# One-hot matrices of an edge group made by eight per-partition-scalar comparisons instead of one comparison of two tensors

## The chip, the cores and the metric

One core of a Trainium2 chip runs the program, alone on the chip. The time is the device time of one execution in microseconds (us), given as the median of three runs. The profile comes from one more execution, recorded by the hardware profiler.

## What is computed

A graph with 6,250 nodes of 256 features and 200,000 edges, sorted by their destination, goes through two layers. Cut to what matters:

```python
h = maximum(layernorm(x), 0)
agg = segment_sum(h[src], dst, 6250)                 # layer 1: one sum per node
x = x + relu((h * (1 + eps) + agg) @ W1 + b1) @ W2 + b2
h = maximum(layernorm(x), 0)
hx = einsum('ni,rio->rno', h, Wrel)                  # 8 edge types, one matrix each
agg = segment_sum(hx[edge_type, src], dst, 6250)     # layer 2: per node, by type
x = x + agg * 0.5**0.5 + bias + (h @ Wloop) * 0.5**0.5
```

The two segment sums are what nearly all of the work is for. Edges with small destinations are many per node ("hot"), since the destinations are drawn from a squared uniform variable.

## The kernel before, in words

The edges are cut into 196 groups of 8 tiles (`KT = 8`) of 128 edges. Layer 1 treats the first 98 groups (hot) by counting and the other 98 by gathering; layer 2 treats the first 22 by counting and the other 174 by gathering. In what follows the groups treated by gathering, 98 and then 174 of them, are simply called groups; the last of each layer has 3 tiles.

**Gathering.** For each tile of a group GpSimd (POOL) issues one indirect DMA (line 779). It reads 128 row numbers out of SBUF (`src_idx`) and fetches 128 rows of 256 floats from HBM into one of three buffers (`rows`, `SLOTS = 3`). Before the first tile of a group it waits until TensorE has finished the group three before. A group has 8 such issues, back to back.

**One-hots.** TensorE sums the rows of a tile by destination with matmuls against a one-hot matrix: 128 edges on the partitions, a window of destinations on the columns, 1.0 where the edge's offset in the window is the column's number. VectorE (DVE) makes the eight matrices of a group ahead of time into one of two buffers (`onehot[:, g % 2]`): in layer 1 with 80 columns (`group_one_hots`, line 1348, from `local`), in layer 2 with 128 columns (`typed_one_hots`, line 1358, from `typed`, which carries the edge type as well). `iota_p` holds 0 to 127 on every partition. The waits ahead of it are for the buffer's former reader; `s_onehot` tells TensorE that a group's matrices are there. In layer 1 the matrices of the next group are made at the third of the eight slots of a round (`q == 2`), in layer 2 at the first, behind the result of a final tile (`finish`, line 1502).

**Scatter.** TensorE waits for a group's rows and one-hots and issues two matmuls a tile (line 1714 in layer 1, line 1783 in layer 2; an f32 matmul shows as two records). VectorE adds the PSUM result to the sums: line 1372, once per group, in layer 1; line 1482 (`add_bin`), once per bin of one to eight tiles, in layer 2.

**Counting.** For the hot edges VectorE makes e_keys with one comparison against a scalar per partition (f16, 490 columns at line 1266 in layer 1, 1568 at line 1273 in layer 2), ScalarE makes e_node, TensorE multiplies them (lines 1665 and 1658) and VectorE adds the counts up (lines 1291 and 1308). TensorE later multiplies the counts with the node features (lines 1680 and 1695). This work is laid out ahead of time over slots of the same rounds, by a table of costs, so that it runs beside the gathering.

**Order.** Each engine's order is written out by hand, round by round, a round being one group with eight slots. Layer 1 ends when every node's second-layer input has been stored, and only then do the gathers of layer 2 start. In layer 2 a final tile (128 nodes, lines 1811 and 1822, 32 + 4 records) is done at the end of a round when all its sums are in.

The whole list of ident and other constants is made at the start; line 1041 among them makes the identity matrix: `nc.vector.tensor_scalar(ident[:], iota_p[:], part_f[:], None, ALU.is_equal)`.

Of the kernel before, what the change touches and what calls it, by code (L numbers as in the profile page):

```python
# [7 lines left out]
ALU = mybir.AluOpType  # L8
# [92 lines left out]
def gnn_program(nc, x, src, dst, edge_type, W1, b1, W2, b2, eps, Wrel, rel_bias, Wloop, out):  # L101
# [3 lines left out]
    P = 128  # L105
    C = D // P
    KT = 8
# [10 lines left out]
    W = 80  # L118
# [224 lines left out]
    with ExitStack() as ctx:  # L343
        def sb(name, shape, dt=F32):
            return ctx.enter_context(nc.sbuf_tensor(name, shape, dt))

        def sem(name):
            return ctx.enter_context(nc.semaphore(name))
# [5 lines left out]
        onehot = sb("onehot", [P, 2, KT, P])  # L354
# [5 lines left out]
        local = sb("local", [P, NR, KT])  # L360
        typed = sb("typed", [P, NG, KT])
# [10 lines left out]
        iota_p = sb("iota_p", [P, P])  # L372
# [154 lines left out]
        s_onehot = sem("s_onehot")  # L527
# [493 lines left out]
        def _(dve):  # L1021
# [323 lines left out]
            def group_one_hots(g):  # L1345
                if g >= 2:
                    dve.wait_ge(s_group, g - 1)
                nc.vector.tensor_tensor(
                    onehot[:, g % 2, :, 0:W], iota_p[:, 0:W].unsqueeze(1).broadcast_to([P, KT, W]),
                    local[:, g].unsqueeze(2).broadcast_to([P, KT, W]), ALU.is_equal).then_inc(s_onehot, 1)  # L1350

            def typed_one_hots(g):
                seq = NR + g - HG1
                if seq - 2 >= NR:
                    dve.wait_ge(s_bin, first_bin[g - 1])
                else:
                    dve.wait_ge(s_group, seq - 1)
                nc.vector.tensor_tensor(  # L1358
                    onehot[:, seq % 2], iota_p[:].unsqueeze(1).broadcast_to([P, KT, P]),
                    typed[:, g].unsqueeze(2).broadcast_to([P, KT, P]), ALU.is_equal).then_inc(s_onehot, 1)  # L1360

            def add_group(seq, zeroed):
                at = dve.value_load(ring_i[0:1, HG + seq:HG + seq + 1], min_val=0, max_val=RING - 1)
# [70 lines left out]
            for r in range(ROUNDS):  # L1434
                now = number[plan[r]] if r in plan else None
                was = number[plan[r - 1]] if r - 1 in plan else None
                g = r - PRE
                for q in range(KT):
# [13 lines left out]
                    if q == 2 and -1 <= g and g + 1 < NR:  # L1452
                        group_one_hots(g + 1)
                    if q == 2 and g + 1 == NR:
                        typed_one_hots(HG1)
# [49 lines left out]
            for r in range(ROUNDS1):  # L1505
                g = HG1 + r
                for q in range(KT):
                    s = LATE + KT * r + q
                    for n in bins_after(r, q):
                        add_bin(n)  # L1510
                    if q == 0 and r - 1 in finals:
                        finish(final_no[finals[r - 1]])
                    if q == 0:
                        if r in finals and finals[r] and finals[r] * P % RING == 0:
                            join_edge(finals[r], first_bin[min(g, NG)])
                        if g + 1 < NG:
                            typed_one_hots(g + 1)
                    for i in range(supers_by(s - 1), supers_by(s)):
                        add_front(i - NSUP, r > JOIN or r == JOIN and q > 1)
                    if q == 1 and r == JOIN:  # L1520
                        join_front(first_bin[g], supers_by(s) - NSUP)
                    n, t = evacuated_by(s - 1), made_by(s - 1)
                    while n < evacuated_by(s) or t < made_by(s):
                        if n < evacuated_by(s):
                            evacuate(n)
                            n += 1
                        if t < made_by(s):
                            make(t)
                            t += 1
# [393 lines left out]
```

## Time and profile before

| | |
|---|---|
| three runs | 2957.11 us median (2953.43 to 2959.79) |
| profiled execution | 2952.73 us, span 2950.9 us, granted TensorE clock 0.922 of full speed |
| PE (TensorE matmul) | 2445.6 us busy, 83% of the span, 16874 instructions |
| POOL (GpSimd) | 2189.1 us, 74%, 2184 instructions |
| DVE (VectorE) | 1490.6 us, 51%, 3457 instructions |
| ACT (ScalarE) | 812.9 us, 28%, 1701 instructions |
| DMA | 345.70 MB, mean 117 GB/s |

Busy time is time in which an instruction of the engine runs; the time between two instructions is not in it. In the span, layer 1 gathers from 53 us to 1077 us, layer 2 gathers from 1103 us to 2920 us; counting of layer 2 ends near 1764 us. The stretches below are cut at these times, and at 140, 778 and 1572 us.

### The profile page before, as it was taken

How to read it: one execution, taken by the hardware profiler on the slowest of the kernel's cores; microseconds unless marked ns; L12 is line 12 of the kernel's file. 1: busy time of each engine (PE TensorE's matmuls, PEld its weight loads, DVE VectorE, ACT ScalarE, POOL GpSimd, SP SyncE). 2: the span in 40 equal slices, each digit the busy share in tenths (PEclk: the TensorE clock that was granted, in tenths of full speed). 3: DMA queues.
4: the chain of work that ended last, by engine and by line, in shares of the span. 5: the costliest groups of instructions: out<-in, count | busy, mean ns of one | idle time of the engine just before them, and what ended most of it. 6: DMA issues, size and time to landing. Idle time of an engine off the chain costs nothing.

```text
span 2950.9 us, 49491 instructions
## 1 busy us (share of the span) xinstructions
PE 2445.6 (83%) x16874; PEld 2221.3 (75%) x16874; DVE 1490.6 (51%) x3457; ACT 812.9 (28%) x1701; POOL 2189.1 (74%) x2184
## 2 busy tenths in 40 slices
PE   2779899999999977889999997767667878778888
PEld 1568899999998975768888886666666767667777
DVE  7866666665677545554444443222222244444443
ACT  6776655555444222122211100000000000000101
POOL 4577777777777767777777777777777777777774
PEclk8799999999999988999999998888888889998999
DMA  8343444444444436333333333333333433333432
GB/s 247 102 115 112 113 121 124 124 124 120 130 124 125 119 119 209 99 97 104 104 104 102 103 108 107 112 109 110 109 107 111 115 107 111 111 109 113 114 114 77
DMA packets 163598, 345.70 MB, mean 117 GB/s; under 512 B 40011, under 2 KB 93193, under 8 KB 163346
## 3 DMA queue, kind: packets, MB, share of 16 engines
q0 software_dynamic: 104064, 284.04, 34.2%
q1 hardware_dynamic: 58604, 56.08, 6.0%
q8 instruction: 136, 2.23, 0.3%
q10 hardware_dynamic: 678, 2.40, 0.3%
q14 instruction: 116, 0.95, 0.1%
HBM read 315.09 MB, written 27.27 MB: 116 GB/s over the span
## 4 chain that ended last, share of the span: by engine, by line
POOL 34%; PE 13%; issue 11%; DVE 3%; DMA 2%; DVEq 1%; ACT 0%; POOLq 0%; ACTq 0%
POOL rows L779 34%; PE psum L1783 5%; PE psum L1822 5%; PE psum L1695 2%; DMA rows<-h_rows,src_idx 2%; DVE big L1482 1%; PE psum L1658 1%; DVEq L1473 1%; PE psum L1811 1%; DVE big L1308 1%; PE psum L1741 0%; DVE onehot L1358 0%; PE psum L1734 0%; DVE w L1502 0%; DMA rest_rows<-x 0%
## 5 line engine op out<-in xcount | busy, mean ns | idle before, releaser
L779 POOL DMA_INDIRECT rows<-h_rows,src_idx x2166 | 2157.5, 996 | 700.1 <-issue 651.2
L1783 PE MATMUL psum<-onehot,rows 128*128 128x128 f32 x5548 | 857.4, 308 | 340.6 <-DMA rows<-h_rows,src_idx 304.4
L1783 PEld LDWEIGHTS psum<-onehot,rows 128*128 128x128 f32 x5548 | 794.9, 219 | 399.5 <-DMA rows<-h_rows,src_idx 339.9
L1482 DVE TENSOR_TENSOR big<-big,psum 128x256 f32 x792 | 333.0, 420 | 679.8 <-PE psum L1783 558.9
L1714 PE MATMUL psum<-onehot,rows 128*128 128x80 f32 x3116 | 457.4, 272 | 32.5 <-DMA rows<-h_rows,src_idx 32.3
L1714 PEld LDWEIGHTS psum<-onehot,rows 128*128 128x128 f32 x3116 | 436.3, 198 | 55.0 <-DMA rows<-h_rows,src_idx 40.1
L1680 PE MATMUL psum<-big 128*128 128x128 f32 x2744 | 416.1, 280 | 9.3 <-DVE big L1291 9.3
L1680 PEld LDWEIGHTS psum<-big 128*128 128x128 f32 x2744 | 397.6, 195 | 24.0 <-DVE big L1291 8.9
L1822 PE MATMUL psum<-store,big 128*128 128x256 f32 x1568 | 346.4, 379 | 0.0
L1822 PEld LDWEIGHTS psum<-store,big 128*128 128x128 f32 x1568 | 297.9, 190 | 40.5
L1665 PE MATMUL psum<-e_keys,e_node 128*128 128x490 f16 x784 | 279.1, 389 | 52.7 <-DVE e_keys L1266 36.4
L879 ACT ACTIVATE e_far<-iota_h,lows 128x128 f16<-128x128 f16 x960 | 305.9, 390 | 5.6 <-DVE keys L1095 1.0
L1291 DVE TENSOR_TENSOR big<-big,psum 128x490 f32 x314 | 209.1, 666 | 181.1 <-PE psum L1665 111.8
L885 ACT ACTIVATE e_node<-e_far,one 128x512 f16<-128x512 f16 x240 | 173.3, 722 | 440.4 <-PE psum L1658 219.1
L1266 DVE TENSOR_SCALAR e_keys<-iota_h,keys 128x490 f16<-128x490 f16 x784 | 265.7, 370 | 33.7 <-PE psum L1665 32.7
L972 ACT COPY big<-zero 128x2048 f32<-128x2048 f32 x49 | 92.9, 1897 | 566.5 <-PE psum L1822 561.5
L1358 DVE TENSOR_TENSOR onehot<-iota_p,typed 128x1024 f32<-128x1024 f32 x174 | 212.2, 1219 | 0.0
L1658 PE MATMUL psum<-e_keys,e_node 128*128 128x392 f16 x704 | 168.0, 344 | 14.8 <-DVE big L1308 5.1
L1502 DVE SCALAR_TENSOR_TENSOR w<-psum,w 128x256 f32<-128x256 f32 x49 | 20.8, 424 | 313.8 <-PE psum L1822 313.8
L965 ACT COPY bias_r<-psum 128x256 f32<-128x256 f32 x49 | 18.2, 372 | 531.6 <-PE psum L1799 531.6
L1665 PEld LDWEIGHTS psum<-e_keys,e_node 128*128 128x128 f16 x784 | 99.6, 132 | 73.2 <-DVE e_keys L1266 38.8
L1273 DVE TENSOR_SCALAR e_keys<-iota_h,typed 128x1568 f16<-128x1568 f16 x176 | 111.8, 653 | 61.8 <-PE psum L1658 61.4
(172 smaller groups left out, 1551.2 us busy)
## 6 DMA issues: line engine op xcount, KB each, us to landing
rows<-h_rows,src_idx POOLq DMA_INDIRECT x2166
h_rows<-h SPq DMA_DIRECT2D x49, 128.0 KB
rest_rows<-x SPq DMA_DIRECT2D x49, 128.0 KB
w<-rest_rows SPq DMA_DIRECT2D x49, 128.0 KB
rows<-in_x_dram SPq DMA_DIRECT2D x12, 512.0 KB, 9.1
h_rows<-big SPq DMA_DIRECT2D x12, 512.0 KB, 5.3
x_in<-in_x_dram SPq DMA_DIRECT2D x48, 128.0 KB
out_dram<-w SPq DMA_DIRECT2D x48, 128.0 KB
```

The costliest lines, as they stand in the source:

```text
L779: pool.indirect_dma_start(out=rows[:, b, k], out_offset=None, in_=table, in_offset=bass.IndirectOffsetOnAxis(ap=of[:, k:k + 1], axis=0),). ...
L879: last = nc.scalar.activation(e_far[:, k], iota_h[:, 0:P], ACT.Square, bias=lows[:, low + k:low + k + 1])
L1266: nc.vector.tensor_scalar(e_key[:, t % NE], iota_h[:, 0:KEYS], keys[:, t:t + 1], None, ALU.is_equal).then_inc(s_made, 1)
L1291: nc.vector.tensor_tensor(cols, cols, bank[COUNT[n % 2]][:, 0:KEYS].rearrange("p (a w) -> p a w", w=WB), ALU.add).then_inc(s_evac, 1)
L1358: nc.vector.tensor_tensor(onehot[:, seq % 2], iota_p[:].unsqueeze(1).broadcast_to([P, KT, P]), typed[:, g].unsqueeze(2).broadcast_to([P, K ...
L1482: nc.vector.tensor_tensor(cols, cols, bank[bin_bank[n]][:, 0:C * P].rearrange("p (r w) -> p r w", r=C * R), ALU.add).then_inc(s_binned, 1)
L1658: mm = nc.tensor.matmul(bank[COUNT1[b]][:, 0:KB], e_node[:, t // NN % 2, t % NN], e_key1[:, (t - HT) % NE1, b * KB:(b + 1) * KB], start=t ...
L1665: nc.tensor.matmul(bank[COUNT[n % 2]][:, 0:KEYS], e_node[:, t // NN % 2, t % NN], e_key[:, t % NE], start=t == a, stop=t == z - 1).then_in ...
L1680: mm = nc.tensor.matmul(bank[DENSED][:, c * WD:(c + 1) * WD], h[:, a, c * P:(c + 1) * P], cnt[:, i % 2, a], start=a == 0, stop=a == NA - 1)
L1714: mm = nc.tensor.matmul(bank[GATHER[seq % 2]][:, c * W:(c + 1) * W], rows[:, b, k, c * P:(c + 1) * P], onehot[:, seq % 2, k, 0:W], start=k ...
L1783: mm = nc.tensor.matmul(bank[bin_bank[n]][:, c * P:(c + 1) * P], rows[:, b, k, c * P:(c + 1) * P], onehot[:, seq % 2, k], start=first_one, ...
L1822: last = nc.tensor.matmul(bank[FRONT][:, 0:D], of, wrel[:, c, r], start=False, stop=c == C - 1 and r == R - 1)
```

## The change

Each of the two functions issues eight instructions, one per tile, in place of one. The comparison of two SBUF tensors (`iota_p` and the group's offsets, both spread out by broadcasting) becomes a comparison of `iota_p` with one scalar per partition, the tile's column of offsets. Waits, buffers, values and the place in VectorE's order stay; the semaphore is raised by the last of the eight.

```diff
             def group_one_hots(g):
                 if g >= 2:
                     dve.wait_ge(s_group, g - 1)
-                nc.vector.tensor_tensor(
-                    onehot[:, g % 2, :, 0:W], iota_p[:, 0:W].unsqueeze(1).broadcast_to([P, KT, W]),
-                    local[:, g].unsqueeze(2).broadcast_to([P, KT, W]), ALU.is_equal).then_inc(s_onehot, 1)
+                for k in range(KT):
+                    last = nc.vector.tensor_scalar(onehot[:, g % 2, k, 0:W], iota_p[:, 0:W], local[:, g, k:k + 1], None,
+                                                   ALU.is_equal)
+                last.then_inc(s_onehot, 1)
 
             def typed_one_hots(g):
...
-                nc.vector.tensor_tensor(
-                    onehot[:, seq % 2], iota_p[:].unsqueeze(1).broadcast_to([P, KT, P]),
-                    typed[:, g].unsqueeze(2).broadcast_to([P, KT, P]), ALU.is_equal).then_inc(s_onehot, 1)
+                for k in range(KT):
+                    last = nc.vector.tensor_scalar(onehot[:, seq % 2, k], iota_p[:], typed[:, g, k:k + 1], None,
+                                                   ALU.is_equal)
+                last.then_inc(s_onehot, 1)
```

## Rows read from the trace of the kernel before

**Rows 1.** Page, part 4: the chain that ended last, by engine.
```profile
POOL 34%; PE 13%; issue 11%; DVE 3%; DMA 2%; DVEq 1%; ACT 0%; POOLq 0%; ACTq 0%
```

**Rows 2.** Page, part 5: the gathers; busy us, mean ns, idle before and its cause.
```profile
L779 POOL DMA_INDIRECT rows<-h_rows,src_idx x2166 | 2157.5, 996 | 700.1 <-issue 651.2
```

**Rows 3.** Busy time by stretch, line 779 alone: stretch, us, POOL busy (count), clock, DMA.
```profile
53.00:140.00 87.00, 53.13 (x56) 0.69 0.40 111
140.00:778.00 638.00, 486.82 (x497) 0.98 0.42 120
778.00:1078.00 300.00, 223.34 (x228) 0.97 0.43 125
1102.00:1572.00 470.00, 362.41 (x352) 0.94 0.42 120
1572.00:1764.00 192.00, 146.79 (x146) 0.98 0.37 104
1764.00:2921.00 1157.00, 884.97 (x891) 0.88 0.39 111
```

**Rows 4.** Lines 779, 1358 and 1348 by themselves: duration ns min/median/max, first and last start.
```profile
L779 POOL DMA_INDIRECT rows<-h_rows,src_idx x2166: 941/947/2000, 53.4 to 2919.3; - x197
L1358 DVE TENSOR_TENSOR onehot<-iota_p,typed x174: 1210/1218/1285, 1085.3 to 2922.6; 128x1024 f32<-128x1024 f32 x174
L1348 DVE TENSOR_TENSOR onehot<-iota_p,local x98: 802/817/884, 79.2 to 1078.6; 128x640 f32<-128x640 f32 x98
```

**Rows 5.** Timeline, 2599.9 to 2603.6 us: start, duration, engine, line; lines 779 and 1358.
```profile
2599.94 0.94 POOL L779 DMA_INDIRECT rows<-h_rows,src_idx  x1 [0.30 <-issue]
2601.00 1.22 DVE L1358 TENSOR_TENSOR onehot<-iota_p,typed 128x1024 f32<-128x1024 f32 x1
2601.19 1.85 POOL L779 DMA_INDIRECT rows<-h_rows,src_idx  x1 [0.30 <-issue]
2603.34 0.95 POOL L779 DMA_INDIRECT rows<-h_rows,src_idx  x1 [0.30 <-issue]
```

**Rows 6.** Waits of POOL, 778 to 1078, then 1764 to 2921: us, times, longest.
```profile
POOL rows L779 <- PE psum L1714: 8.7, 7, 4.7
...
POOL rows L779 <- PE psum L1783: 3.4, 11, 0.3
```

**Rows 7.** Two comparisons with a scalar per partition, lines 1041 and 1266: ns min/median/max.
```profile
L1041 DVE TENSOR_SCALAR ident<-iota_p,part_f x1: 286/286/286, 5.8 to 5.8; 128x128 f32<-128x128 f32 x1
L1266 DVE TENSOR_SCALAR e_keys<-iota_h,keys x784: 317/345/590, 56.2 to 1006.4; 128x490 f16<-128x490 f16 x196
```

**Rows 8.** Timeline at 56, 106 and 291 us: unbroken runs of line 1266, gathers beside them.
```profile
56.05 0.95 POOL L779 DMA_INDIRECT rows<-h_rows,src_idx  x1 [0.30 <-issue]
56.20 2.15 DVE L1266 TENSOR_SCALAR e_keys<-iota_h,keys 128x490 f16<-128x490 f16 x7
57.30 0.94 POOL L779 DMA_INDIRECT rows<-h_rows,src_idx  x1 [0.30 <-issue]
...
106.89 1.88 DVE L1266 TENSOR_SCALAR e_keys<-iota_h,keys 128x490 f16<-128x490 f16 x7
...
291.39 1.72 POOL L779 DMA_INDIRECT rows<-h_rows,src_idx  x1 [0.30 <-issue]
291.61 1.37 DVE L1266 TENSOR_SCALAR e_keys<-iota_h,keys 128x490 f16<-128x490 f16 x5
```

**Rows 9.** Waits of PE: 140 to 778, 778 to 1091, 1102 to 1572, 1572 to 1764, 1764 to 2921.
```profile
PE psum L1714 <- DMA rows<-h_rows,src_idx: 32.0, 25, 3.5
...
PE psum L1665 <- DVE big L1291: 8.7, 11, 2.1
...
PE psum L1783 <- DMA rows<-h_rows,src_idx: 54.8, 17, 19.4
...
PE psum L1783 <- DMA rows<-h_rows,src_idx: 3.0, 1, 3.0
...
PE psum L1783 <- DMA rows<-h_rows,src_idx: 246.6, 64, 7.0
```

## The prediction, made before the changed kernel ran

> **What bounds the kernel now.** I read the chain that ended last first: POOL has 34% of it, more than twice PE's 13% [rows 1], although PE is busier over the span. So the question is whether the gathers set the pace. The row of line 779 says yes: 2157.5 us in 2166 gathers and 700.1 us of idle before them, 651.2 of it "issue", which waits for nothing [rows 2]. 2166 gathers at 0.996 + 0.30 us are 2807 us of a span of 2951.
>
> Then I looked at what one gather takes. The median is 947 ns, the mean 996, the longest 2000 [rows 2, 4]. The gap lies in single gathers that are held, and the timeline shows by what: a one-hot comparison runs from 2601.00 to 2602.22; the gather that starts at 2601.19 takes 1.85 us instead of 0.95 and ends at 2603.04, 0.82 after the comparison; its neighbours take 0.94 and 0.95 [rows 5]. A gather that started before the comparison is not held. So a gather needs something early in its run (about 0.13 us in, 0.95 - 0.82) that VectorE's comparison of two SBUF tensors keeps from it until it ends.
>
> What this holding costs by stretch is busy time less 0.947 us a gather [rows 3, 4]: 41.2 us in 1764 to 2921 (884.97 - 891 x 0.947), 8.5 in 1572 to 1764, 29.1 in 1102 to 1572, 7.4 in 778 to 1078, 16.2 in 140 to 778, 0.1 before. In the last stretch nothing but line 1358 is left to hold a gather for long, so its price is 41.2 / 111 groups = 0.37 us per one-hot.
>
> Whether a shorter gather shortens the kernel depends on who else is late. In 1764 to 2921 POOL waited for PE never longer than its ordinary 0.30 us [rows 6], and PE waited 246.6 us for rows, 2.2 us a group [rows 9]: bound by POOL. The same holds in 140 to 778 (PE waits 32.0 us for rows) and 1102 to 1572 (54.8, of which one wait of 19.4 is the start of layer 2). In 1572 to 1764 PE waits 3.0 us for rows, and in 778 to 1091 it is VectorE's line 1291 that leads PE's waits, with 8.7 us, while POOL waits 8.7 us for PE [rows 6, 9]: in these two PE sets the pace, and a faster gather only waits.
>
> **What is added.** The new instruction stands in the trace once, word for word: line 1041 compares iota_p, 128 columns, with a scalar per partition, 0.286 us [rows 7]. In an unbroken run the next starts before the last has ended: seven of line 1266 take 1.88 us undisturbed [rows 8] where one takes 0.345 [rows 7], so each further one costs (1.88 - 0.345) / 6 = 0.256, 0.09 less than it lasts. Eight new ones take 0.286 + 7 x 0.197 = 1.67 us. With gathers beside them the same seven took 2.15 [rows 8], 0.27 more; in proportion the eight take 1.67 + 0.24 = 1.91, against 1.22: +0.69 us per group in layer 2. With 80 columns the instruction is a little shorter: 384 columns fewer are 0.40 us from line 1358 to 1348 [rows 4], 1.04 ns a column; 48 columns are 0.05 us at that rate and 0.025 at half of it, so 0.24 to 0.26. I take 0.26, which makes 0.26 + 7 x 0.17 = 1.45, with gathers 1.66, against 0.82: +0.84 us per group in layer 1. VectorE gets 174 x 0.69 + 98 x 0.84 = 202 us on top of 1490; by its share of the span that is no bound, so what counts is who waits behind the one-hots.
>
> **What is removed, and what stays of it.** The two-tensor comparison goes, and the hold of 0.37 us with it. What eight short ones hold instead is bounded by the runs of line 1266. The timeline has 16 unbroken runs of four or more, the first at 56.20, the last at 291.61. In the first the gathers beside it take 0.95 and 0.94: nothing is held, though VectorE is busy without a gap. In the last a gather takes 1.72 [rows 8], 0.77 too long. The other 14 together add some 0.2 us. (0.77 + 0.2) / 16 = 0.06 us per run, which I take; the ends are 0 and the whole chain, which is a rival below.
>
> The Trainium skill ("SBUF — State Buffer", section "SBUF: two separate sides") says that VectorE and GpSimd share one pair of ports, held for a whole instruction by whichever comes first, both against a comparison with two SBUF inputs (where GpSimd reads SBUF) and against a one-input operation in its two-port mode. For the old comparison this trace agrees (1.85 us for 0.95). For the short ones it does not: line 1266 never takes more than 0.590 us beside gathers of 0.947, so it does not wait out a gather. By the rule the change loses; that is the third rival.
>
> **The sum, stretch by stretch.**
> - 1764 to 2921, 111 groups: -41.2 + 111 x 0.06 = -34.5. The later one-hots delay VectorE's add_bin by 0.69 us and with it PE, which waits 2.2 us a group for rows; that covers 0.69 and the 0.31 by which rows come earlier. Without the cover the 0.69 would cost 77. Late next is PE with its final tiles, near the end.
> - 1102 to 1572, 44 groups: -44 x 0.37 + 44 x 0.06 = -13.6; the other 12.8 of its 29.1 belongs to line 1273 and stays. PE's 35 us of waits for rows (54.8 - 19.4) can give that back.
> - 1572 to 1764, 18 groups: no gain, PE bounds. VectorE's 0.69 per group delays counts that PE waits for: 0 to 12 us. A third, 4, since VectorE idles about half the time and works a delay off.
> - 140 to 778, 62 groups: a hold grows with the square of the comparison's length (chance and depth), 0.37 x (0.817 / 1.218)^2 = 0.17; less 0.06 this is -62 x 0.11 = -6.8. PE's 32.0 us of waits cover it.
> - 778 to 1091, 28 groups: no gain; 0.84 per group is 0 to 24 us. PE waited for line 1291 eleven times there [rows 9]; a delay reaches the 2 to 3 us behind a one-hot, a quarter of a round, and I take 5.
> - The tail behind the last one-hot: +0.7.
>
> Together -34.5 - 13.6 + 4 - 6.8 + 5 + 0.7 = -45.2. The profiled execution took 2952.73, so 2907.5; the median of the runs shown is 4.4 above it, so 2912.
>
> **Rivals.**
> 1. *VectorE's delay reaches PE wherever PE bounds.* Both upper ends: 12 + 24 in place of 4 + 5, so -45.2 + 27 = -18: 2939. For it: the counting waits on two PSUM buffers that VectorE empties. Against: VectorE has idle time in both stretches.
> 2. *Slower: the chain shuts the gather out until its end.* The eight follow without a gap, and the gather at 291.39 was held by the run of five for nearly all of it [rows 8]. A gather then waits for the end of a chain of 1.67 us (VectorE not delayed); it comes at any time in the first 1.25 us (0.95 + 0.30), so 1.05 us on average, 0.68 more than now, on 111 + 44 groups: +105; in layer 1 1.45 - 0.63 - 0.17 = 0.65 on 62: +40; with PE's 10, +155: 3112. It decides once the mean hold passes 0.37, about one chain in three shut out. One run in 16 shows it.
> 3. *Slower: the scalar form waits for a whole gather.* Only the 0.30 us between two gathers would be left, for two of the eight at most: four gathers, 5 us a chain, +3.8 a group; after 2.2 us of cover 1.6 a group x 111, and nearly all of it where PE bounds (46 groups x 3.8): about +350, 3300. The stretched 2.15 us for seven speaks against it. This is the rule above.
> 4. *Nothing to measure*: PE's final tiles take back in the last stretch what the gathers give, and the two PE-bound stretches take the rest. For it: PE is busy 83%. About 2955.
>
> **How the numbers follow.** The forecast has 0.66, its own range 2893 to 2930. Rival 1 and mixtures with it up to 2951 have 0.17; rival 4 0.07; rival 2, with milder forms of it, 0.08; rival 3 0.02. A measurement of this kernel tells 0.2%, 5.9 us, from no change. Faster is 0.83 (0.66 + 0.17), same 0.07, slower 0.10. If nothing is held any more and PE loses nothing, the sum is -68 and the time 2889; the range goes from 2888 to 2945, and leaves out slightly under 2 in 10, mostly above.
>
> **What would show it.** Gathers in 1764 to 2921: mean from 0.993 to about 0.955, busy over count. The one-hot lines: 0.29 us each, a group of eight in 1.7 to 2.0. No gather of 1.5 to 2 us beside a one-hot. PE's wait for rows in the last stretch shrinks by some 80 + 35 us and stays above zero; POOL's wait for PE grows in 1572 to 1764. Wrong would be: gathers of 1.5 us or more beside the chains (rival 2), one-hots of 0.5 us and more (rival 3), waits of PE for lines 1291, 1308 or 1482 that grow by more than 20 us in the two PE-bound stretches (rival 1).

## The result, and the profile after

The changed kernel takes 2938.35 us (median of 4 runs, 2930.5 to 2940.05), the kernel before 2955.52 in the same comparison: a ratio of 0.9931 [0.9916, 0.9946]. It is faster, by about 17 us by the medians and 20 by the ratio, where the forecast was 45. The profiled execution took 2930.5 us, the shortest of the four, span 2928.7, against 2952.73 and 2950.9 before: 22.2 us less, and these 22.2 are what the ledger below takes apart.

The page's part 4, the chain that ended last, shows the first surprise beside [rows 1]: POOL's share has grown a little, PE's from 13% to 30%, DVE's from 3% to 11%.

```profile
POOL 37%; PE 30%; issue 15%; DVE 11%; DVEq 3%; DMA 1%; ACT 1%; ACTq 0%
```

The gathers did what was forecast. The windows of line 779, to be held against [rows 3] (stretch, us, POOL busy and count, clock, DMA share, GB/s; the cuts are moved to the same groups):

```profile
143.00:771.00 628.00, 476.81 (x497) 0.98 0.42 122
...
1116.00:1572.00 456.00, 348.93 (x352) 0.96 0.42 124
1572.00:1767.00 195.00, 139.30 (x145) 0.99 0.36 102
1767.00:2888.00 1121.00, 846.59 (x892) 0.91 0.40 115
```

The last line gives 846.59 / 892 = 0.949 us a gather, 0.993 before. The lines by themselves, as in [rows 4] (duration ns min/median/max, first and last start, shapes):

```profile
L779 POOL DMA_INDIRECT rows<-h_rows,src_idx x2166: 940/946/2467, 53.4 to 2886.3; - x197
...
L1349 DVE TENSOR_SCALAR onehot<-iota_p,local x784: 236/252/13016, 79.1 to 1091.7; 128x80 f32<-128x80 f32 x196
...
L1360 DVE TENSOR_SCALAR onehot<-iota_p,typed x1392: 266/279/514, 1097.9 to 2901.0; 128x128 f32<-128x128 f32 x199
```

The medians of the new instructions are 0.252 and 0.279 us, where 0.26 and 0.286 were taken. One figure does not belong: a maximum of 13016 ns for line 1349 (the eight overlap, so a second one, 12885 ns, is held over the same time).

**The ledger.** The same group of edges can be found in both traces by counting gathers, so the difference can be read at any point (us, profiled executions; groups 0 to 97 are layer 1's, 98 to 271 layer 2's; a step is the difference gained or lost since the row above):

| point | before | after | difference so far | this step | forecast |
|---|---|---|---|---|---|
| end of TensorE's scatter, group 96 | 1082.68 | 1082.02 | -0.7 | -0.7 | -1.8 |
| first gather of layer 2 | 1102.63 | 1116.03 | +13.4 | **+14.1** | 0 |
| group 142 starts | 1572.78 | 1572.36 | -0.4 | -13.8 | -13.6 |
| group 160 starts | 1763.99 | 1767.40 | +3.4 | +3.8 | +4 |
| last gather ends | 2920.20 | 2887.25 | -33.0 | -36.4 | -34.5 |
| span ends | 2950.86 | 2928.7 | -22.2 | **+10.8** | +0.7 |

Four terms came out within 2 us. Two places that the sum had at nearly nothing, the seam between the layers and the tail behind the last gather, took 24 us back.

**The seam.** Timeline of the kernel after, from the last gather of layer 1 to the first of layer 2 (start, duration, engine, line, operation, count, idle before):

```profile
1076.71 5.34 POOL L789 MEMSET big<- 128x6272 f32 x1
1077.91 14.07 DVE L1349 TENSOR_SCALAR onehot<-iota_p,local 128x80 f32<-128x80 f32 x8
1081.97 1.82 POOL L790 MEMSET big<- 128x2048 f32 x1
1083.71 7.15 POOL L792 MEMSET big<- 128x8448 f32 x1
...
1094.65 0.69 PE L1725 MATMUL psum<-ident,big 128*128 128x128 f32 x2 [12.63 <-DVE x L1415]
...
1115.97 1.70 DVE L1273 TENSOR_SCALAR e_keys<-iota_h,typed 128x1568 f16<-128x1568 f16 x3
1116.03 2.47 POOL L779 DMA_INDIRECT rows<-h_rows,src_idx  x1 [25.16 <-DMA h_rows<-h]
```

and the same place in the kernel before:

```profile
1077.35 5.35 POOL L789 MEMSET big<- 128x6272 f32 x1
1078.57 0.82 DVE L1348 TENSOR_TENSOR onehot<-iota_p,local 128x640 f32<-128x640 f32 x1
...
1102.63 0.95 POOL L779 DMA_INDIRECT rows<-h_rows,src_idx  x1 [11.11 <-DMA h_rows<-h]
```

As soon as layer 1's gathers are issued, GpSimd clears three buffers for layer 2, 14 us of memsets. The chain of eight for layer 1's last group starts 1.20 us into the first memset and ends at 1091.98, 1.12 us after the third has ended at 1090.86; it takes 14.07 us, 13.016 of them one instruction. VectorE is where the last groups' sums are worked up, so TensorE waits 12.63 us behind it, the last rows of h are stored later, and the first gather of layer 2 comes 13.4 us later. Before, the two-tensor comparison ran at the same place in its ordinary 0.82 us.

**The tail.** Waits of TensorE from 2650 us to just behind the last gather, before (to 2921 us; line, what it waited for: us, times, longest):

```profile
PE psum L1783 <- DMA rows<-h_rows,src_idx: 28.6, 11, 4.3
PE psum L1783 <- DVE big L1482: 12.2, 24, 2.7
```

and after (to 2890 us), all there is:

```profile
PE psum L1785 <- DVE big L1484: 27.7, 33, 1.7
```

TensorE no longer waits for rows there at all. It waits for VectorE's add_bin (line 1484, before 1482), and the timeline shows why:

```profile
2843.26 1.80 DVE L1360 TENSOR_SCALAR onehot<-iota_p,typed 128x128 f32<-128x128 f32 x8
...
2844.90 0.96 DVE L1484 TENSOR_TENSOR big<-big,psum 128x256 f32 x2
2845.36 3.48 PE L1785 MATMUL psum<-onehot,rows 128*128 128x128 f32 x16 [1.71 <-DVE big L1484]
```

The chain for the next group stands in VectorE's order ahead of the add that frees TensorE's PSUM bank. TensorE stands still for 1.71 us, and no slack in its wait for rows is left to pay for it. The matmuls of its last group begin 17.6 us after the last gather has ended, before 7.2 us after it; this is called the lag below. After:

```profile
2886.30 0.95 POOL L779 DMA_INDIRECT rows<-h_rows,src_idx  x1 [0.30 <-issue]
...
2904.82 2.31 PE L1785 MATMUL psum<-onehot,rows 128*128 128x128 f32 x12
```

and before:

```profile
2919.25 0.95 POOL L779 DMA_INDIRECT rows<-h_rows,src_idx  x1 [0.30 <-issue]
...
2927.44 2.31 PE L1783 MATMUL psum<-onehot,rows 128*128 128x128 f32 x12
```

### The profile page after: what moved, and what is told of

It reads as the page before. It is cut to its first block, busy times and chain, and to the rows that moved or that the text cites. A ratio compares the mean times of both kernels' runs of the same rounds, so it can differ in the third digit from the quotient of the medians.

```text
span 2928.7 us, 51395 instructions
## 1 busy us (share of the span) xinstructions
PE 2444.2 (83%) x16874; PEld 2204.8 (75%) x16874; DVE 1641.7 (56%) x5361; ACT 813.2 (28%) x1701; POOL 2112.7 (72%) x2184
## 4 chain that ended last, share of the span: by engine, by line
POOL 37%; PE 30%; issue 15%; DVE 11%; DVEq 3%; DMA 1%; ACT 1%; ACTq 0%
POOL rows L779 37%; PE psum L1824 6%; PE psum L1785 6%; PE psum L1682 5%; PE psum L1697 4%; PE psum L1716 4%; DVE big L1484 2%; DVE onehot L1360 2%; DVE big L1308 2%; DVEq L1475 2%; PE psum L1667 1%; DVE big L1291 1%; DVE onehot L1349 1%; PE psum L1813 1%; DMA rows<-h_rows,src_idx 1%
## 5 line engine op out<-in xcount | busy, mean ns | idle before, releaser
L779 POOL DMA_INDIRECT rows<-h_rows,src_idx x2166 | 2081.1, 961 | 743.9 <-issue 645.9
L1785 PEld LDWEIGHTS psum<-onehot,rows 128*128 128x128 f32 x5548 | 775.8, 213 | 367.9 <-DMA rows<-h_rows,src_idx 243.4
L1716 PEld LDWEIGHTS psum<-onehot,rows 128*128 128x128 f32 x3116 | 436.9, 198 | 45.5 <-DMA rows<-h_rows,src_idx 30.3
L1682 PEld LDWEIGHTS psum<-big 128*128 128x128 f32 x2744 | 398.6, 195 | 24.0 <-DVE big L1291 10.8
L1667 PE MATMUL psum<-e_keys,e_node 128*128 128x490 f16 x784 | 281.8, 392 | 56.4 <-DVE e_keys L1266 38.5
L1360 DVE TENSOR_SCALAR onehot<-iota_p,typed 128x128 f32<-128x128 f32 x1392 | 297.7, 302 | 0.0
L1349 DVE TENSOR_SCALAR onehot<-iota_p,local 128x80 f32<-128x80 f32 x784 | 161.5, 309 | 0.0
```

Source lines behind the costliest of these rows:

```text
L779: pool.indirect_dma_start(out=rows[:, b, k], out_offset=None, in_=table, in_offset=bass.IndirectOffsetOnAxis(ap=of[:, k:k + 1], axis=0),). ...
L1349: last = nc.vector.tensor_scalar(onehot[:, g % 2, k, 0:W], iota_p[:, 0:W], local[:, g, k:k + 1], None, ALU.is_equal)
L1360: last = nc.vector.tensor_scalar(onehot[:, seq % 2, k], iota_p[:], typed[:, g, k:k + 1], None, ALU.is_equal)
L1667: nc.tensor.matmul(bank[COUNT[n % 2]][:, 0:KEYS], e_node[:, t // NN % 2, t % NN], e_key[:, t % NE], start=t == a, stop=t == z - 1).then_in ...
L1682: mm = nc.tensor.matmul(bank[DENSED][:, c * WD:(c + 1) * WD], h[:, a, c * P:(c + 1) * P], cnt[:, i % 2, a], start=a == 0, stop=a == NA - 1)
L1716: mm = nc.tensor.matmul(bank[GATHER[seq % 2]][:, c * W:(c + 1) * W], rows[:, b, k, c * P:(c + 1) * P], onehot[:, seq % 2, k, 0:W], start=k ...
```

## Experiments

Two theories. **S**: the seam's loss is the memsets holding the scalar form (not PE's work, nor the gathers). **T**: the tail's loss is the chain standing ahead of the adds, once TensorE is the late one (not the sheer sum of VectorE's work). The rival to both is that the gain was smaller because VectorE as a whole got 151 us more to do (1490.6 to 1641.7 us busy). Ratios are to the kernel before on the same chip, with 95% intervals; its medians were 2949.95 and 2951.43 in the two comparisons.

**The memsets made to wait until the chains are done (seam_wait).** Changed kernel, plus

```diff
             pool.wait_ge(s_super, NSUP)
+            pool.wait_ge(s_onehot, NR + 1)
             nc.gpsimd.memset(cnt1, 0.0)
```

> The changed kernel, with one wait more on GpSimd: the three memsets between the layers (5.3 + 1.8 + 7.2 us) start only when the first one-hot group of layer 2 has been made. Theory (port): the chain of layer 1's last group, 14.07 us in the changed kernel, was shut out by the memsets; here it takes 1.5 us, the last one-hot of layer 1 and the first of layer 2 are both ordinary, layer 2's first gather starts near 1103 us instead of 1116, and the time falls by 11 to 14 us against the changed kernel, to about 0.989 of the kernel before. Rival (place): the 14 us belong to that place in VectorE's program and have nothing to do with the memsets; the chain still takes 14 us and the time stays at 0.993 or gets worse.

2921.87 us, 0.9898 [0.9882, 0.9913]. Timeline at the seam:

```profile
1082.08 1.45 DVE L1350 TENSOR_SCALAR onehot<-iota_p,local 128x80 f32<-128x80 f32 x8
...
1089.42 1.65 DVE L1361 TENSOR_SCALAR onehot<-iota_p,typed 128x128 f32<-128x128 f32 x8
...
1091.20 5.32 POOL L790 MEMSET big<- 128x6272 f32 x1 [11.07 <-DVE onehot L1361]
...
1098.20 7.14 POOL L793 MEMSET big<- 128x8448 f32 x1
1106.66 2.46 POOL L779 DMA_INDIRECT rows<-h_rows,src_idx  x1 [1.32 <-DMA h_rows<-h]
```

The same eight instructions of layer 1's last group take 1.45 us again. The first gather of layer 2 starts at 1106.7, 9.4 us sooner than in the changed kernel, though not at the 1103 expected. It waits 1.32 us for the last rows of h after the memsets have ended at 1105.3, so it is not the memsets that set this time: layer 1 ended 3.4 us later in this execution. From layer 1's last gather to layer 2's first it is 26.5 us, against 39.3 in the changed kernel and 25.3 before, so nearly all of the loss is back. By the ratios the kernel is 10 us faster than the changed one (17 by the second measurement of that, below), where 11 to 14 were expected. The tail did not move (lag 19.0 us). S holds, and T's place is separate from it.

**Each half of the change alone (layer2_only, layer1_only).** One of the two functions goes back to one comparison of two tensors, `group_one_hots` in layer2_only, `typed_one_hots` in layer1_only, whose edit to the changed kernel is this:

```diff
             def typed_one_hots(g):
...
-                for k in range(KT):
-                    last = nc.vector.tensor_scalar(onehot[:, seq % 2, k], iota_p[:], typed[:, g, k:k + 1], None,
-                                                   ALU.is_equal)
-                last.then_inc(s_onehot, 1)
+                nc.vector.tensor_tensor(
+                    onehot[:, seq % 2], iota_p[:].unsqueeze(1).broadcast_to([P, KT, P]),
+                    typed[:, g].unsqueeze(2).broadcast_to([P, KT, P]), ALU.is_equal).then_inc(s_onehot, 1)
```

> Scalar form in layer 2 alone; layer 1 keeps the comparison of two tensors. Theory (port): no chain of layer 1 meets the memsets, but the first chain of layer 2 (at 1085 us in the kernel before) does, with about 6 us of memset left, of which part is on the path: the time falls by 3 to 13 us against the changed kernel, 0.989 to 0.992 of before. Its gathers from 1764 us on gain 36 us as in the changed kernel, and PE's tail gives back 10. If layer 1's one-hots were worth something by themselves, this kernel would be slower than the changed one.

> Scalar form in layer 1 alone; layer 2 keeps the comparison of two tensors. Theory: the 9 us that the gathers gain by group 72 are lost to PE before layer 1 ends, and the memsets hold the last chain for 14 us, so it is 12 to 14 us slower than before (1.004 to 1.005). Rival (place): if the 14 us have to do with the longer VectorE program as a whole, they are not there with half of it, and the time is that of before or 1 to 2 us under it.

Layer 2 alone: 2924.08 us, 0.9911 [0.9897, 0.9924]. Layer 1 alone: 2966.61 us, 1.0051 [1.0037, 1.0064], slower by 15 us. Timeline at the seam with layer 2 alone:

```profile
1076.08 0.82 DVE L1348 TENSOR_TENSOR onehot<-iota_p,local 128x640 f32<-128x640 f32 x1
...
1077.72 5.34 POOL L789 MEMSET big<- 128x6272 f32 x1
...
1084.72 7.16 POOL L792 MEMSET big<- 128x8448 f32 x1
...
1086.66 6.54 DVE L1359 TENSOR_SCALAR onehot<-iota_p,typed 128x128 f32<-128x128 f32 x8
```

and with layer 1 alone:

```profile
1078.84 5.34 POOL L789 MEMSET big<- 128x6272 f32 x1
1079.99 14.12 DVE L1349 TENSOR_SCALAR onehot<-iota_p,local 128x80 f32<-128x80 f32 x8
```

Whichever chain of the scalar form falls into the memsets is shut out until they end: the first of layer 2 here (6.54 us instead of 1.65; memsets end at 1091.88), the last of layer 1 there (14.12 us). Layer 1's half gives nothing back: its gathers are shorter, TensorE bounds the end of layer 1, and the seam's 14 us are what is left. With layer 1 alone the gathers of the last stretch keep 39.8 us of holding (41.2 before), and the tail's lag is 6.0 us. So the whole gain, and the tail's loss (lag 15.5 us with layer 2 alone), come from layer 2's half.

**The chain spread over four slots, behind the adds (spread).** Changed kernel; in layer 2 two of the eight are made at each of the slots 1 to 4 instead of all at slot 0, and the waits stand ahead of the first two alone:

```diff
-            def typed_one_hots(g):
+            def typed_one_hots(g, a=0, z=KT):
...
-                for k in range(KT):
+                for k in range(a, z):
...
-                last.then_inc(s_onehot, 1)
+                if z == KT:
+                    last.then_inc(s_onehot, 1)
...
-                        if g + 1 < NG:
-                            typed_one_hots(g + 1)
+                    if 1 <= q <= 4 and g + 1 < NG:
+                        typed_one_hots(g + 1, 2 * q - 2, 2 * q)
```

> The changed kernel with layer 2's eight comparisons of a group made two each behind the add_bins of slots 1 to 4 instead of all eight at slot 0, so that VectorE empties PSUM banks before it goes on with one-hots. Theory (bins): the chain of 1.7 us ahead of the first add_bin is what holds PE in the last 30 groups (PE's waits for line 1484 from 2650 us on: 27.7 us); here these fall below 15 us, PE's lag behind the last gather falls from 17.6 us to under 10, and the time falls by 6 to 10 us against the changed kernel (0.990 to 0.991 of before). Rival (PE's own work): from 2650 us on PE is simply full with scatters and final tiles; the lag stays at 15 us or more and the time within 3 us of the changed kernel's.

2908.52 us, 0.9863 [0.9848, 0.9878]. Waits of TensorE from 2650 to 2890 us:

```profile
PE psum L1787 <- DVE big L1486: 15.1, 57, 0.6
PE psum L1787 <- DMA rows<-h_rows,src_idx: 10.8, 10, 3.3
```

and the timeline of VectorE there:

```profile
2804.35 0.42 DVE L1486 TENSOR_TENSOR big<-big,psum 128x256 f32 x1 [1.55 <-PE psum L1787]
2804.68 0.48 DVE L1361 TENSOR_SCALAR onehot<-iota_p,typed 128x128 f32<-128x128 f32 x2
2805.27 0.42 DVE L1486 TENSOR_TENSOR big<-big,psum 128x256 f32 x1
```

VectorE has the same comparisons to make, yet TensorE waits for rows again and lags 7.7 us at the end. The granted TensorE clock of 2650 to 2860 us was 0.97 here and 0.96 in the changed kernel, so the clock does not explain it. T holds against the rival: it is how the work is laid out in VectorE's order (later and in pieces), not its sum. It gained more than was expected, some 20 us instead of 6 to 10. By the points of the ledger, 10 are the tail (lag 17.6 to 7.7) and 3 the stretch from group 160 to the last gather. Group 160 starts at 1758.7 instead of 1767.4: 4 of these 9 us are the stretch from group 142 to group 160 (191.3 us, 195.0 in the changed kernel, 191.2 before), so the loss that the prediction had put there is gone too; 1 lies before it; the other 4 are the earlier first gather (1112.2 instead of 1116.0), and that one is no gain of the edit, since layer 1, whose program is the same, ended 3.5 us earlier in this execution. In its stretch of 771 to 1000 us the granted clock was 0.99, 0.96 in the changed kernel; whether that is the cause was not tested. Nor was it tested whether moving the chain or splitting it does the work.

**Both repairs, in two ways (seam_spread, seam_pair_spread).** The first is spread with the wait of seam_wait. The second is spread with the one-hots of the two groups at the seam in the old form:

```diff
             def group_one_hots(g):
+                if g == NR - 1:
+                    nc.vector.tensor_tensor(
+                        onehot[:, g % 2, :, 0:W], iota_p[:, 0:W].unsqueeze(1).broadcast_to([P, KT, W]),
+                        local[:, g].unsqueeze(2).broadcast_to([P, KT, W]), ALU.is_equal).then_inc(s_onehot, 1)
+                    return
...
+                if g == HG1:
+                    nc.vector.tensor_tensor(
+                        onehot[:, seq % 2], iota_p[:].unsqueeze(1).broadcast_to([P, KT, P]),
+                        typed[:, g].unsqueeze(2).broadcast_to([P, KT, P]), ALU.is_equal).then_inc(s_onehot, 1)
+                    return
```

> The spread kernel, with the comparison of two tensors kept for the two groups whose one-hots are made beside the three memsets between the layers (the last of layer 1, the first of layer 2). Theory (port): what the memsets shut out is the scalar form, not VectorE as such, so beside the memsets these two take 0.8 and 1.2 us as in the kernel before, the first gather of layer 2 starts near 1098 us instead of 1112, and the time is 11 to 14 us under the spread kernel's: 0.981 to 0.983 of before. Rival: whatever VectorE does there is held until the memsets end, and the time stays at 0.986.

> The spread kernel with GpSimd's wait of seam_wait. Theory (port): the memsets start after the first one-hots of layer 2 and then end near 1101 to 1105 us, about when layer 2 may start; it gains 8 to 12 us on the spread kernel (0.982 to 0.984 of before), and stays 2 to 5 us behind the kernel that keeps the two-tensor comparison for two groups. Rival: no gain, 0.986.

2901.15 us, 0.9835 [0.9818, 0.9852], and 2900.1 us, 0.9829 [0.9813, 0.9845]: equal, where the wait had been expected 2 to 5 us behind. Keeping the old form at the seam had been expected to gain 11 to 14 us on spread; by the ratios it is 8. Timeline of seam_pair_spread at the seam:

```profile
1072.48 5.34 POOL L789 MEMSET big<- 128x6272 f32 x1
...
1074.67 0.82 DVE L1349 TENSOR_TENSOR onehot<-iota_p,local 128x640 f32<-128x640 f32 x1
...
1079.49 7.15 POOL L792 MEMSET big<- 128x8448 f32 x1
...
1081.38 1.22 DVE L1366 TENSOR_TENSOR onehot<-iota_p,typed 128x1024 f32<-128x1024 f32 x1
```

Beside the same memsets the old form takes its ordinary 0.82 and 1.22 us. So the seam's price belongs to the scalar form alone. In this kernel the seam (26.1 us from layer 1's last gather to layer 2's first, 25.3 before) and the tail (30.2 us from the last gather to the end, 30.7 before) are again what they were in the kernel before. Both repairs together are 1.7% faster than before, some 50 us. These are the best kernels of the study.

**The order alone, with the old form (pair_later).** Kernel before, the layer-2 comparison moved to slot 2:

```diff
-                        if g + 1 < NG:
-                            typed_one_hots(g + 1)
+                    if q == 2 and g + 1 < NG:
+                        typed_one_hots(g + 1)
```

> The kernel before, comparison of two tensors everywhere, but layer 2's one-hots made at slot 2 of a round instead of slot 0. Theory (bins): in the kernel before PE waits for rows up to the end, so that its order on VectorE is worth little: within 0.2% of before, 0.997 to 1.001. Rival: the order alone is worth what the spread kernel gained over the changed one (0.7%), whatever the form of the comparison: 0.991 to 0.994.

2952.49 us, 1.0005 [0.9993, 1.0016]: no change. Waits of TensorE from 2650 to 2921 us:

```profile
PE psum L1783 <- DMA rows<-h_rows,src_idx: 34.9, 13, 4.6
PE psum L1783 <- DVE big L1482: 12.7, 18, 0.8
```

TensorE waits for rows anyway, so where VectorE puts the old comparison, all at slot 0 or all at slot 2, does not matter. What spread gains is the scalar form's own loss coming back, not a gain that the old order had left lying.

**The changed kernel again (changed_again)**, beside these runs:

> The changed kernel once more, unaltered, as a measure of how far its time repeats on this chip beside the others: 0.992 to 0.995 of before; its chain at the seam takes 14 us and PE lags 15 us or more behind the last gather.

2936.47 us, 0.9955 [0.994, 0.9971], at the edge of the 0.992 to 0.995 expected: the gain is 13 us by this ratio. The seam's chain took 13.36 us and the lag at the end was 19.0, so both losses are there in a second execution.

## Why the prediction was wrong in size

**What bounds the kernel, and the hold: right.** The hold is gone with the two-tensor form. Of 93 gathers of more than 1.4 us 5 are left, in the last stretch none of 41. Of the five, three are in layer 2: the first gather (2.47 us) is held by three comparisons of line 1273, one of 2.29 us by a two-tensor addition (line 1492), and one, at 1552.11, takes 1.91 us beside a chain that runs on into line 1273. The longest one-hot in the last stretch takes 0.514 us. The timeline, as in [rows 5]:

```profile
2843.26 1.80 DVE L1360 TENSOR_SCALAR onehot<-iota_p,typed 128x128 f32<-128x128 f32 x8
2844.00 1.01 POOL L779 DMA_INDIRECT rows<-h_rows,src_idx  x1 [0.30 <-issue]
```

**The cost of the chain: right, a little high.** 1.67 us (median; 1.94 at most) in layer 2, 1.49 in layer 1 (but for the one at the seam). The working had 1.91 and 1.66 with gathers beside them, so a group costs 0.45 and 0.67 us more than before where 0.69 and 0.84 were taken.

**The residual hold: smaller than taken.** 2.7 us over 112 chains is 0.024 us, against 0.06. With it the gathers of 1764 to 2921 became 38.5 us shorter (41.2 - 2.7) where 34.5 were forecast; POOL's waits for TensorE there grew from 3.4 to 7.4 us and took 4.0 of it back, and its ordinary pauses between gathers shrank by 1.7 (268.2 to 266.5), which leaves the -36.4 of the ledger to within 0.2. That this term came so close is in part luck: the hold was taken 4.0 us too high, and the sum had no waits of POOL, which took as much. 1102 to 1572 gave -13.8 against -13.6, and 1572 to 1764 gave +3.8 against +4: TensorE bounds there, its waits for line 1308 grew from 5.5 to 11.2 us, and POOL's wait for it grew as announced, from 1.3 to 13.1 us. With the chain spread the +3.8 becomes +0.1, so it was the place of the one-hots, as the prediction had it; the third that it took of its 0 to 12 us was a guess that came true.

**Layer 1: right in its total, not in its parts.** The gathers ran 8.8 us ahead by group 72, more than the 6.8 forecast, and lost nearly all of it by group 88 (0.4 left), where TensorE bounds and 5 had been put; the two errors cancel by luck. The sign is POOL's waits for TensorE from 771 to 1077 us, which were 8.7 us in [rows 6]:

```profile
POOL rows L779 <- PE psum L1716: 24.8, 13, 6.8
```

**The seam: the step that is missing.** The sum goes from 778 to 1091 straight to 1102 to 1572. What stands between them, three memsets of 14.3 us on the engine that shares something with VectorE, is in no term: it was put at nothing without a reason, since that the two-tensor comparison ran through it unharmed says nothing of the scalar form. It cost 14.1 us. The rule weighed in the prediction was the one that mattered, and it was weighed against one of GpSimd's two kinds of work only. The Trainium skill ("SBUF — State Buffer", section "SBUF: two separate sides") has VectorE, in its two-port mode or with two SBUF inputs beside an operation that reads SBUF, and GpSimd share a pair of ports that whichever starts first keeps for its whole instruction. That the scalar form runs in this mode no view names. Beside gathers the traces disagree: 558 comparisons of line 1360 lie wholly within a gather, and none of them takes more than 0.289 us. Of the 392 one-hots of both lines that took more than 0.33 us, 352 outlast a gather and end 0.02 to 0.12 us after it, so a gather holds them in its last part only, and no chain of eight took more than 1.94 us. Beside memsets, which have no input, they agree for both forms (the two-tensor form keeps its 0.82 and 1.22 us), and go further: the scalar form's hold went through three of them back to back (13.016 us in one comparison; 5.34 + 1.82 + 7.15 us of memsets). The old trace held no scalar comparison beside a memset, so it could not show this; the price was to be had from the rule and the three rows of memsets, as a rival for that place.

**The tail: a cover taken as a mean.** The other step that failed is "PE, which waits 2.2 us a group for rows; that covers 0.69 and the 0.31 by which rows come earlier". 246.6 us over 111 groups is 2.2, but over the last 270 us the kernel before has only 28.6 us, 1.1 a group, hardly more than the 1.0 that it was to cover, and that in 11 waits, not one a group. In 1767 to 2350 us of the kernel after TensorE still waits for rows and hardly for adds:

```profile
PE psum L1785 <- DMA rows<-h_rows,src_idx: 152.7, 39, 6.4
PE psum L1785 <- DVE big L1484: 1.4, 2, 0.8
```

from 2350 to 2650 it is level:

```profile
PE psum L1785 <- DMA rows<-h_rows,src_idx: 25.8, 13, 6.2
PE psum L1785 <- DVE big L1484: 25.6, 31, 1.3
```

and then the cover is gone. The announced sign, a wait for rows that "stays above zero", holds for the stretch (178.5 us are left, 68 less and not 115) and fails at its end, which is the part that sets the end of the kernel. "Late next is PE with its final tiles, near the end" named the place, and priced it at 0.7 where it cost 10.8.

**The rivals.** Rivals 2 and 3, with a gather or a comparison waiting the other out beside gathers, did not set the time: of 174 chains in layer 2 one has a gather of 1.5 us or more beside it that its own comparisons helped to hold (1.91 us, at 1552.11), and a comparison that waited for a gather's end lost some 0.23 us at most (0.514 instead of 0.279). Rival 1's time, 2939, is nearly the one measured, but not its mechanism: in 1572 to 1764 the step was +3.8, and layer 1 ended level. Rival 4's mechanism, PE taking back at the end what the gathers give, took part of it, though by the chain ahead of the adds and not by the final tiles. With both missed terms repaired the kernel gains some 50 us, near the 45 forecast, but not by the forecast's terms alone: the +4 of 1572 to 1764 is gone, the last stretch gives 40 in place of 34.5, and layer 1 ended some 4 us earlier for a reason that stays open.

## What to carry to other kernels

A changed form of an instruction meets everything that its neighbours do, so list, for each engine that it can collide with, every kind of instruction that falls beside it, the rare ones between two phases too, and price each pair by itself. A wait that is to cover a delay is read at the end of the stretch, where the delay becomes the end of the kernel, and not as a mean over it. Work that is not urgent belongs behind the instruction that frees what another engine waits for: with the chain moved and split, the same comparisons leave TensorE's lag at 7.7 us, where it was 7.2 without them.

## What the runs showed of the hardware

A comparison with a scalar per partition (128 x 80, f32, SBUF to SBUF) that VectorE starts 1.2 us into a GpSimd memset does not finish its run of eight until GpSimd's whole back-to-back row of memsets has ended, 14.07 us instead of 1.45; a comparison of two SBUF tensors beside the same memsets takes its ordinary 0.82 and 1.22 us. Beside an indirect DMA issue on GpSimd it is the other way round: the two-tensor form holds the gather to as much as 2.0 us instead of 0.95 [rows 4, 5], the short scalar comparisons cost it 0.024 us a chain in the last stretch. That is not so of every scalar comparison: three of line 1273 (f16, 1568 columns, 1.70 us together) held the first gather of layer 2 to 2.47 us. Which instruction is the harmless one depends on what GpSimd does beside it, and on how long the instruction is or in which type; these two were not separated.
